# SyncE's trips through DRAM as two requests, other steps for its loads, and a longer lead of the maxima

## The edit

`LEAD` goes from 18 to 26. A trip through DRAM was a store, a wait for it, and the load back, all in one function; now store and load are functions of their own, called some steps apart. The three loads of a head pair are asked for at its steps 4, 8 and 12 rather than together at step 1 of the next. The weight piece for the next sum is asked for one step after the last sum's step, rather than 3 steps ahead of its own; pieces to be rounded 8 steps ahead rather than 5. The normalizing of a head pair comes at step 28 of the next one rather than 22, the tail's at 38 rather than 21 at the earliest, and the sums every 5.3 steps rather than 5.5.

```diff
-LEAD = 18.0
+LEAD = 26.0
...
 DEN_STEP = {FIRST_STEP[8 * hp + 8] + 3: hp for hp in range(7)}
-REC_STEP = {FIRST_STEP[8 * hp + 8] + 11: hp for hp in range(7)}
-CTX_STEP = {FIRST_STEP[8 * hp + 8] + 19: hp for hp in range(7)}
+GATHER_STEP = {x + 6: hp for x, hp in DEN_STEP.items()}
+REC_STEP = {x + 11: hp for x, hp in DEN_STEP.items()}
+SPREAD_STEP = {x + 18: hp for x, hp in DEN_STEP.items()}
+CTX_STEP = {x + 25: hp for x, hp in DEN_STEP.items()}
+STORE_STEP = {x + 33: hp for x, hp in DEN_STEP.items()}
 TERN_STEP = {5 + int(5.75 * m): m for m in range(NW)}
-SUM_STEP = {3 + int(5.5 * j): j for j in range(NB)}
+SUM_STEP = {3 + int(5.3 * j): j for j in range(NB)}
...
-LOAD_T_STEP = {x - 5: m for x, m in TERN_STEP.items() if m >= 3}
-LOAD_S_STEP = {x - 3: j for x, j in SUM_STEP.items() if j >= 1}
+LOAD_T_STEP = {max(x - 8, 0): m for x, m in TERN_STEP.items() if m >= 3}
+LOAD_S_STEP = {x + 1: j + 1 for x, j in SUM_STEP.items() if j + 1 < NB}
...
-TAIL_STEP = {max(FIRST_STEP[57 + u] + 3, FIRST_STEP[56] + 21 + u): u
+TAIL_STEP = {max(FIRST_STEP[57 + u] + 3, FIRST_STEP[56] + 38 + u): u
              for u in range(7)}
...
+        def fetch_sum(wi):
             e.wait_ge(d_acc, 16 * (wi + 1))
...
+        def gather_den(hp):
             e.wait_ge(d_den, 16 * (hp + 1))
...
+        def return_rec(hp):
+            b = hp % 2
             e.wait_ge(d_rec, 16 * (hp + 1))
...
         e.wait_ge(g_mt0, 1)
+        spread_sum(0)
         for m in range(3):
             load_t(m)
         load_s(0)
-        spread_sum(0)
-        load_hp(1)
+        fetch_sum(0)
...
-            if hp >= 1 and u == 0 and i == 1 and hp < 7:
-                load_hp(hp + 1)
...
+            if hp < 7 and x == FIRST_STEP[8 * hp] + 4:
+                load_k(hp + 1)
+            if hp < 7 and x == FIRST_STEP[8 * hp] + 8:
+                load_q(hp + 1)
+            if hp < 7 and x == FIRST_STEP[8 * hp] + 12:
+                load_v(hp + 1)
...
-            if x - 8 in THR_STEP:
-                threshold(THR_STEP[x - 8])
+            if x - 14 in THR_STEP:
+                threshold(THR_STEP[x - 14])
```

More of the change, by code:

```diff
@@ L459, in program_sync, with load_k, load_q, load_v @@
                 load_first(c // 2)
-        def load_hp(hp):
-            b = hp % 2
+        def load_k(hp):
             if hp >= 2:
                 e.wait_ge(t_pv, LAST_STEP[8 * (hp - 2) + 7] + 1)
-            e.dma_start(kS[b][:],
+            e.dma_start(kS[hp % 2][:],
                         kt_h.ap()[hp * 128:(hp + 1) * 128, :]
-                        ).then_inc(d_kvq[b], 16)
-            e.dma_start(qS[b][:],
+                        ).then_inc(d_kvq[hp % 2], 16)
+        def load_q(hp):
+            e.dma_start(qS[hp % 2][:],
                         qt_h.ap()[hp * 128:(hp + 1) * 128, :]
-                        ).then_inc(d_kvq[b], 16)
-            e.dma_start(vS[b][:],
+                        ).then_inc(d_kvq[hp % 2], 16)
+        def load_v(hp):
+            e.dma_start(vS[hp % 2][:],
                         vt_h.ap()[hp * 128:(hp + 1) * 128, :]
-                        ).then_inc(d_kvq[b], 16)
+                        ).then_inc(d_kvq[hp % 2], 16)
         def turn_maxima(n):
@@ L570, in program_sync @@
                 spread_sum(THR_STEP[x])
+            if x - 6 in THR_STEP:
+                fetch_sum(THR_STEP[x - 6])
             if x in DEN_STEP:
                 store_den(DEN_STEP[x])
[L573 to L576, removed]
+            if x in GATHER_STEP:
+                gather_den(GATHER_STEP[x])
+            if x - 1 in REC_STEP:
+                spread_rec(REC_STEP[x - 1])
+            if x in SPREAD_STEP:
+                return_rec(SPREAD_STEP[x])
+            if x in STORE_STEP:
+                store_ctx(STORE_STEP[x])
             if x in TAIL_STEP:
```

## What the kernel has to compute

```python
q, k = rope(q), rope(k)
probs = softmax(q @ k.T / sqrt(64) + causal)
x = x + layernorm((probs @ v) @ wo)

def weight_quant(w):
    s = 1 / clip(mean(abs(w)), 1e-5)
    return clip(round(w * s), -1, 1) / s
def bitlinear(x, w):
    return act_quant(x) @ weight_quant(w).T
h = silu(bitlinear(z, w_gate)) * bitlinear(z, w_up)     # z = layernorm(x)
x = x + layernorm(bitlinear(h, w_down))
```

## Where the time went without the edit

| | us |
|---|---|
| median of 3 runs | 2331.41 |
| lowest and highest | 2310.32, 2401.78 |
| profiled execution, its own time | 2304.44 |
| its span (slowest core; 2276.5 to 2302.9 over the cores) | 2302.9 |
| TensorE busy | 1977.6 (86%) |
| VectorE busy | 1415.6 (61%) |
| ScalarE busy | 990.1 (43%) |
| GpSimd busy | 695.4 (30%) |

### Its profile

How to read it: one execution, slowest core, us unless ns; L and a number is a source line. 1 busy time by engine, 2 the same in 40 slices (tenths; PEclk the granted TensorE clock), 3 DMA queues, 4 the chain that set the end, 5 groups by cost and what they waited for, 6 DMA issues and landing times.

```text
span 2302.9 us, 42280 instructions; the slowest of 8 cores (2276.5 to 2302.9 us)
## 1 busy us (share of the span) xinstructions
PE 1977.6 (86%) x14592; PEld 925.3 (40%) x14592; DVE 1415.6 (61%) x2017; ACT 990.1 (43%) x1124; POOL 695.4 (30%) x622
## 2 busy tenths in 40 slices
PE   0689888699897788979889997969999999999997
PEld 0234333244443344434444443434444444444443
DVE  1567665577675566757677777636456555665453
ACT  0223232277775566867666765622122121222121
POOL 2245444044544434534454543400000000000000
PEclk9999999599998898989999997979999999999999
DMA  9558864444534335353522315121212221221211
GB/s 150 151 162 219 235 183 147 108 112 121 176 102 148 104 115 164 94 169 116 117 87 72 116 60 121 33 61 44 62 49 57 60 64 47 60 58 49 50 33 46
DMA packets 230358, 237.36 MB, mean 103 GB/s; under 512 B 161918, under 2 KB 192894, under 8 KB 225406
## 3 DMA queue, kind: packets, MB, share of 16 engines
q1 hardware_dynamic: 218492, 209.50, 32.3%
q0 software_dynamic: 9360, 8.39, 2.6%
q10 hardware_dynamic: 2304, 16.78, 2.2%
HBM read 175.67 MB, written 33.79 MB: 91 GB/s over the span
## 4 chain that ended last, share of the span: by engine, by line
PE 57%; DMA 11%; DVE 7%; issue 7%; DVEq 6%; POOLq 4%; POOL 2%; ACT 2%; SPq 2%; ACTq 0%
PE lp L1425 11%; PE dp L1439 10%; PE kqp L1245 8%; PE mp L1299 5%; PE ob L1372 5%; PE vp L1260 4%; PE st L1334 3%; PE st L1345 3%; PE ob L1381 3%; PE cp L1410 2%; DVE pm L1033 2%; DMA sums<-acc 2%; DMA wab<-wdt 2%; DVEq L1121 2%; POOLq L721 1%
## 5 line engine op out<-in xcount | busy, mean ns | idle before, releaser
L873 ACT ACTIVATE pT<-st 128x1024 bf16<-128x1024 f32 x512 | 515.8, 1023 | 195.4 <-PE st L1345 135.0
L1033 DVE TENSOR_REDUCE pm<-mp 128x2 f32<-128x1024 f32 (+2 forms) x384 | 437.9, 1140 | 160.3 <-PE mp L1299 91.0
L1038 DVE TENSOR_REDUCE pm<-mp 128x1 f32<-128x512 f32 (+1 forms) x384 | 262.3, 683 | 141.0 <-PE mp L1299 77.8
L1299 PE MATMUL mp<-kS,qS 64*128 64x512 bf16 (+3 forms) x1280 | 297.3, 369 | 58.4 <-DVE pm L1033 48.1
L1334 PE MATMUL st<-fold,ones 64*128 64x512 bf16 (+1 forms) x1152 | 257.8, 383 | 94.8 <-ACT pT L873 62.8
L895 ACT ACTIVATE sgb<-lp,sgu 128x512 f32<-128x512 f32 x128 | 87.8, 687 | 477.8 <-PE lp L1425 477.8
L1425 PE MATMUL lp<-wgS,xqT 128*128 128x512 fp8e4 x1024 | 246.0, 384 | 35.7 <-DVE hbuf L1162 29.8
L1345 PE MATMUL st<-qS,kS 64*128 64x256 bf16 (+1 forms) x2304 | 256.9, 272 | 0.0
L1162 DVE SCALAR_TENSOR_TENSOR hbuf<-lp,sgu,sgb 128x512 f32<-128x512 f32 x128 | 95.7, 749 | 249.7 <-PE lp L1425 240.5
L1425 PE MATMUL lp<-wuS,xqT 128*128 128x512 fp8e4 x1024 | 242.7, 380 | 0.0
L1372 PE MATMUL ob<-pT,vS 128*64 128x256 bf16 (+1 forms) x2304 | 236.0, 286 | 1.3 <-ACT ev L910 0.7
(11 more groups left out here) (125 smaller groups left out, 2412.0 us busy)
## 6 DMA issues: line engine op xcount, KB each, us to landing
xin<-x SPq DMA_DIRECT2D x32, 512.0 KB, 5.4
wab<-wgt ACTq DMA_DIRECT2D x16, 1024.0 KB, 8.4
wst<-wgt SPq DMA_DIRECT2D x32, 512.0 KB, 5.7
wab<-wut SPq DMA_DIRECT2D x32, 512.0 KB, 4.6
wab<-wdt SPq DMA_DIRECT2D x32, 512.0 KB, 4.3
wst<-wut SPq DMA_DIRECT2D x32, 512.0 KB, 5.6
wst<-wdt SPq DMA_DIRECT2D x32, 512.0 KB, 4.5
kt<-ro SPq DMA_DIRECT2D x32, 256.0 KB, 3.2
```

The source lines that it names most:

```text
L873: e.activation(pT[:, pb:pb + 1024], st[:, pa:pa + 1024], AF.Exp, scale=0.125).then_inc(s_exp, 1)
L1033: e.reduce_max(bass.AP(pm, po, [[64, 128], [8, 2]]), bass.AP(mp, 0, [[1536, 128], [512, 2], [1, wid]]), axis=AX).then_inc(v_mx, 1)
L1038: e.reduce_max(pm[:, po:po + 1], mp[:, 1024:1024 + wid], axis=AX).then_inc(v_mx, 1)
L1299: i = e.matmul(mp[:, o:o + w], qS[b][lo:hi, s * 128:(s + 1) * 128], kS[b][lo:hi, ko:ko + w], start=(hf == 0 or half == 1), stop=(not tail) ...
```

## Expected

The prediction took TensorE's attention waits behind SyncE's standing, not bandwidth, as the loss. Gains of 55 us (waits) and 8 us (clock), minus 5 us (lead), made 58 us from 2308 us: 2250 us, range 2210 to 2300 us.

## On the chip

The kernel now needs 3.9% less time.

The changed kernel took 2224.35, 2224.45 and 2244.93 us; runs in which the cores of one die showed a lower granted clock and a longer time are left out here and in all tables below. Its ratio to the kernel before is 0.9609, with a 95% interval of 0.95 to 0.9717: it is faster. The profiled execution has a span of 2222.9 us on its slowest core, beside 2302.9 us before.

What follows compares the result with a forecast made beforehand.

Steps and rivals of the forecast that it cites:

- the main mechanism: In attention, SyncE stands on its stores and asks late for weight pieces; ScalarE stands before it, TensorE before ScalarE.
- 55 us out of 94.6 us of waits for exponentials and folded maxima: TensorE's attention waits, 62.8 + 14.9 us for exponentials and 16.9 us for folded maxima: 55 us of them would go.
- the single weight buffer: In attention, the single buffer for weight sums stays, so not all of the 94.6 us of waits would go.
- the 48.1 us behind VectorE's maxima stay: TensorE's 48.1 us of waits behind VectorE's maxima stay, as a longer lead gives no more PSUM buffers.
- 8 us for the clock: Fewer stalls should leave TensorE's clock higher, with matmuls nearer 91 ns than 99 ns: 8 us gained for all.
- the stall that the prediction read: Between 700 and 800 us: denominators' store 6.49 us, reciprocals' trip, then a weight piece landing at 743.60 us, 7.47 us later.
- The 6 us that the prediction read from a window of 100 us: Between 700 and 800 us, 723 matmuls cost 99 ns each against 91 ns at full clock: 6 us.
- a cost, 5 us net: The larger lead puts 8 units of maxima before the first scores, costing about 5 us net.
- 4.3 steps in place of 3: In attention, the weight piece is asked for right after its buffer is free, 4.3 steps ahead instead of 3.
- The forecast's slow side: SyncE's wait for ScalarE's sum and later normalizing stall 15 us in each of seven head pairs: 2355 us; over 2% slower 0.05.

## Afterwards

### Why the prediction was right or wrong

The forecast was faster, 2250 us in a range of 2210 to 2300 us; the kernel took 2224 us in two runs and 2245 us in a third, 0.9609 of before (0.95 to 0.9717). The direction and the main mechanism held, the sizes were low: 58 us were forecast, the profiled spans differ by 80.0 us (2302.9 to 2222.9).

**The main cause.** The gain is that requests no longer stand behind something slow in SyncE's single order. ScalarE needs a 512 KB piece of weights every five steps for a sum and has one buffer for it; whatever SyncE stands on delays the next piece, ScalarE waits for it with the exponentials behind, and TensorE waits for those. Before, SyncE stood 114.2 us on its own trips through DRAM (a store, a wait for it, the load back), 85.0 us on GpSimd's normalizing and 39.1 us on the weighing that frees the key buffer; after, 10.7 us on its trips and nothing worth a row on the other two. TensorE's waits for the exponentials fell from 77.7 to 26.4 us. Putting only the trips back together, with the normalizing at its old step, cost about 38 us (2258.13 to 2267.32 us), putting only the load steps back about 54 us (2273.73 to 2281.78 us), putting the key, query and value loads back about 17 us (2238.31 to 2245.11 us), and the lead back about 9 us (2232.0 to 2236.73 us). These losses are good to some 10 us, as the runs come from several chips.

**The parts don't all add up.** In the kernel before, the split trips with the later normalizing, and nothing else, brought 37 us (ratio 0.9838) and the load steps alone 15 us (0.9935). Both together gave 0.977 (2257.31 us at the fastest), the product of the two: they add up, although the load steps then leave no net gain in TensorE's waits with the trips joined (25 us less for the exponentials, 19 more behind VectorE, 6 more for folded maxima). What doesn't add up is the load steps with the rest. The trips with the longer lead and the separate key, query and value loads, but with the old load steps, gave 0.9891, slower than the trips alone; with the new load steps the same lead and loads bring the kernel from 0.977 to 0.9609. So the load steps are worth 15 us alone and 54 us in the finished kernel. The waits fit one reason: SyncE stood 553.0 us behind GpSimd's split of the maxima with the old load steps and the long lead, 427.1 us with the split trips alone, and 439.3 us in the changed kernel. A longer lead puts more turning of maxima ahead of each request for a piece, unless the request is moved ahead of it. That the lead does this, and not the separate loads, is argued and was not run.

**Step by step.** The prediction took 55 us out of 94.6 us of waits for exponentials and folded maxima, by reason of the single weight buffer. It was 68 us: 77.7 + 16.9 us became 26.4 us. The reason given for the rest, the single buffer, fits one stall that was read: in the changed kernel a piece asked for at 737.11 us landed 14.90 us later, and the exponentials stood behind it. Of the 16.9 us, 10.1 were one wait before the first scores. SyncE asked for the first folded maxima at 431.50 us there, after the sums' trip and the second pair's loads; in the changed kernel it asks at 420.49 us.

It said that the 48.1 us behind VectorE's maxima stay. They rose to 61.0 us, 52.2 to 64.8 with the short pieces, by 12.6 us. The longer lead did it: with the lead alone put back to 18 they are 52.1 us, and on every core they are 42.0 to 52.1 us with 18 and 60.3 to 66.3 us with 26. The step held for the rest of the change and missed for the lead, which it named as the reason for no change.

It took 8 us for the clock. In proportion that gain was the one most mis-sized. TensorE's busy time for the same 14592 matmuls fell from 1977.6 to 1957.1 us, 20.5 us (15 to 29 us core by core). In the kernel before, TensorE stood up to 13.3 us at a stretch and then worked at half rate; these windows are of the kernel before, around the stall that the prediction read.

```profile
732.00:746.00 14.00, 5.61 (x62) 2.78 (x64) 5.39 (x6) 5.17 (x7) 3.17 (x1) 0.88 0.69 185
746.00:753.00 7.00, 7.00 (x48) 2.66 (x46) 2.79 (x4) 4.36 (x6) 3.23 (x3) 0.51 0.66 215
753.00:760.00 7.00, 6.44 (x75) 3.25 (x70) 5.68 (x7) 6.01 (x7) 4.33 (x4) 1.00 0.42 114
```

After the stall, TensorE is busy for all 7 us at a granted clock of 0.51, 1.2 GHz, and does 48 matmuls, 146 ns each; in the next 7 us, at 1.00 (2.4 GHz), 75 at 86 ns. One stall cost about 3 us more after its end (48 times 60 ns). The Trainium skill, "TensorE: Matmul & The Clock Gate", section "What's actually happening", says that the throttled state is the default and that activity releases it; by that rule a long wait is paid for once more after its end. The trace agrees: 0.51 after a stretch with 5.61 of 14 us busy, and 1.00 in the stretch that follows the 7 busy us. The 6 us that the prediction read from a window of 100 us was a fair size for one such window, but it then took only 8 us for all.

The sum of the measured terms, slowest core against slowest core: 68.2 us of waits gone, 12.6 us new, 20.5 us less busy, 76.1 us of the 80.

It took the lead as a cost, 5 us net. With the lead alone at 26 rather than 18 the first scores did come 10.4 us later in the mean of the eight cores; against the kernel before that doesn't show (443.4 against 443.5 us on core 7), since there they waited for the sums' trip. But the last head pair, with fewer maxima left to make, became 19 us shorter in the mean, and the last exponential came 7 us earlier (from 21.4 us earlier on one core to 8.1 us later on another). The fastest runs say 9 us for the lead. So this step probably has the wrong sign: the lead's cost was counted and its return was not. The intervals of the ratios overlap and don't settle it.

It named the load steps only as 4.3 steps in place of 3, without a term of their own. They were worth the most when taken back, 54 us. With one request of them back, the one for the sum's piece, 28 us were lost; SyncE's program then has the turning of maxima ahead of the request, and GpSimd, which rounds weights for 9.6 us and normalizes for 4.5 us in a row, holds it there. The forecast's slow side, that SyncE waits in order for ScalarE's sum before the next maxima are turned, did happen (177.9 us of such waits before, 253.7 us after) and cost nothing that shows: TensorE's waits for folded maxima are gone, and with the lead back at 18 they are 3.9 us. Nor did the later normalizing hold back the evacuation: TensorE waits 0.3 us for it, 0.7 before.

**Left open:** what of the trips' 37 us is the split and what the later normalizing; whether the pieces to be rounded or the tighter sums make the second half of the load steps' 54 us; and the exact worth of the lead and of the key, query and value loads, whose ratios (0.9699 and 0.9713) have intervals that touch the changed kernel's.

### What to carry to other kernels

An engine that issues everyone's transfers in one order is a shared resource, though it is never busy: list what its queue waits for, and move each wait to a place where it has long been met, by making a store and its return two requests with other work between them. The Trainium skill says the same in "DMA: Bandwidth & Descriptors", section "Rules for kernel authors" (issue early, compute, wait late), and its section "Two DMAs through the same engine are not ordered" is why the wait between store and return can't simply be dropped; the runs here agree with the first, 37 us for the split with the later normalizing in the kernel before, and none tried the second. Ask for a buffer that others wait on before the waits of less urgent work, and test such parts by taking each out of the finished kernel as well as by adding it to the old one: here the same part measured 54 us one way and 15 us the other.

### What the runs showed of the hardware

A store of a few hundred bytes can take as long as a large transfer when it is asked for among large ones. In the kernel before, 0.5 KB of sums, asked for after three pieces of 512 KB and one more, took 22.29 us to land, and 16 KB of denominators, asked for behind 2.5 MB of keys, queries and values, 6.49 us. SyncE's own timeline in the kernel before (start us, us, line, what) shows the order of the first:

```profile
402.37 2.78 SPq L504 DMA_DIRECT2D wst<-wgt  x3
405.18 0.64 SPq L510 DMA_DIRECT2D wab<-wut  x1
405.93 0.52 SPq L487 DMA_DIRECT2D sums<-acc  x1
428.28 0.33 SPq L490 DMA_DIRECT2D acr<-sums  x1
```

In the changed kernel the sums are asked for ahead of the pieces, at 403.66 us, right behind the first keys, queries and values, and SyncE still waited for the store to land until just before 420.05 us, some 16 us. So a place ahead of the pieces did not make the store quick, and what holds it stays open. The three returns of the sums took 6.1 to 11.5 us there. And requests themselves can take long: one request for a piece held SyncE's queue 10.34 us there, right after three others for pieces, where 0.33 us is usual.
